# Rope's products, sums and low parts placed on other engines, in an attention and feed-forward kernel on eight cores

## The edit

- Rope: ScalarE's two crosswise copies are gone. VectorE multiplies the PSUM bank by the cosine, and, with two operations of 64 partitions, the other half of the bank by the sine table (whose signs are exchanged on the host). The bank is free when all three are done.
- Inside the steps the rope sum (`rotated`) and the low part (`qk_low`) are GpSimd's. At start-up they stay on VectorE.
- The high casts of the weights of the steps (except the last two `wq` halves) are ScalarE's; GpSimd waits for them and subtracts the low parts.
- `p_blocks`, `p_moved`, `pM_hi` and `pM_lo` have buffers of their own.
- TensorE: `times_v(s - 1, 6)` before `turn_p(s, 0)`, the first projection before `times_v(s, 1)`, the last head's scores after the value projection in full steps. In an even step the `wk` weights are split first. The other engines' calls follow this order.

```diff
-            todo += [("wo", n, 0), ("wo", n, 1), ("wk", n + 2, 0)]
+            todo += [("wk", n + 2, 0), ("wo", n, 0), ("wo", n, 1)]
...
+    high_on_act = [w for w in sum(step_splits, []) if w[:2] != ("wq", G)]
...
-        p_blocks, p_moved = (b[:, 1, :].rearrange("p (h k) -> p h k", h=H) for b in (rope_a, rope_s))
-        pM_hi, pM_lo = oT_hi, oT_lo
+        p_blocks, p_moved = sb("p_blocks", [P, H, P]), sb("p_moved", [P, H, P])
+        pM_hi, pM_lo = sb("pM_hi", [P, HP], F32R), sb("pM_lo", [P, HP], F32R)
...
@@ move, on SyncE
-                sp.wait_ge(rope_sum, step_rope(s - 1, 1) + 1)
@@ GpSimd
+            def rotated(r):
+                pool.wait_ge(rope_sin, r + 1)
+                nc.gpsimd.tensor_tensor(rope_a[:, r % 2, :], rope_a[:, r % 2, :], rope_s[:, r % 2, :], ALU.add)\
+                    .then_inc(rope_sum, 1)
+            def qk_low(r):
+                what, n, half = rope_order[r]
+                pool.wait_ge(qk_hi_done, r + 1)
+                src = rope_a[:, r % 2, :]
...
+                    nc.gpsimd.tensor_tensor(k_lo[dst], src, k_hi[dst].bitcast(F32), ALU.subtract)\
+                        .then_inc(qk_split, 1)
...
             for s in range(STEPS):
+                if before is not None and step_value(s - 1) is not None:
+                    rotated(before)
+                    qk_low(before)
+                if todo and not is_light(s):
+                    split(*todo.pop(0))
+                if more:
+                    norm(s + 1, 0)
+                    norm(s + 1, 1)
+                if todo and not is_light(s):
+                    split(*todo.pop(0))
+                if more:
+                    norm(s + 1, 2)
+                if first is not None:
+                    rotated(first)
+                    qk_low(first)
+                if has_moved(s):
+                    moved_low(s)
+                if more:
+                    norm(s + 1, 3)
+                if late is not None:
+                    rotated(late)
+                    qk_low(late)
...
@@ TensorE
                 if s:
                     times_v(s - 1, TV - 2)
+                    times_v(s - 1, TV - 1)
                 turn_p(s, 0)
-                if s:
-                    times_v(s - 1, TV - 1)
                 turn_p(s, 1)
...
-                times_v(s, 1)
                 if first is not None and s:
                     pe.wait_ge(y_added, s)
                     project(first)
+                times_v(s, 1)
                 turn_p(s, 3)
...
                 times_v(s, 2)
-                if more and not is_light(s):
-                    scores(s + 1, 3)
                 turn_p(s, 4)
                 if first is not None:
-                    pe.wait_ge(rope_cos, first + 1)
+                    pe.wait_ge(rope_sin, first + 1)
                     if value is not None:
                         project_v(value)
                     else:
                         project(second)
+                if more and not is_light(s):
+                    scores(s + 1, 3)
                 times_v(s, 3)
@@ ScalarE
-            def swap(r):
...
-                act.wait_ge(wo_ready, s)
-                nc.scalar.copy(pM_hi[:], rope_s[:, 1, :]).then_inc(pM_hi_done, 1)
+                act.wait_ge(o_ready, s)
+                nc.scalar.copy(pM_hi[:], moved_flat).then_inc(pM_hi_done, 1)
...
+            def split_high(kind, n, half):
...
+                act.wait_ge(*loaded((kind, n, half)))
+                nc.scalar.copy(hi, raw_weights((kind, n, half))).then_inc(w_high, 1)
@@ VectorE
-            def times_cos(r):
...
-            def times_sin(r):
...
+            def times_tables(r):
...
+                dve.wait_ge(proj_ready, r + 1)
...
+                nc.vector.tensor_tensor(to_cos, bank, cos, ALU.mult).then_inc(rope_cos, 1)
+                nc.vector.tensor_tensor(to_sin[upper], bank[lower], sin[lower], ALU.mult)
+                nc.vector.tensor_tensor(to_sin[lower], bank[upper], sin[upper], ALU.mult).then_inc(rope_sin, 1)
```

More of the change, by code:

```diff
@@ L128, in attention_ffn @@
     split_on_pool = [w for w in split_order if w not in split_first]
+    high_on_act = [w for w in sum(step_splits, []) if w[:2] != ("wq", G)]
+    high_on_pool = [w for w in split_on_pool if w not in high_on_act]
     ctx = ExitStack()
@@ L194, in attention_ffn @@
         stage_in = [sem("stage_in0"), sem("stage_in1")]
+        w_high = sem("w_high")
         w_hi_done, w_split = sem("w_hi_done"), sem("w_split")
@@ L380, in split @@
                 src = raw_weights((kind, n, half))
[L381 to L400, removed]
+                if (kind, n, half) in high_on_act:
+                    pool.wait_ge(w_high, high_on_act.index((kind, n, half)) + 1)
+                else:
+                    if kind == "wk" and n:
+                        pool.wait_ge(proj_ready, rope_at[("k", n - 1, 1)] + 1)
+                    if kind == "wv" and n:
+                        pool.wait_ge(v_proj, 4 * n)
+                    if kind == "wq" and n:
+                        pool.wait_ge(proj_ready, rope_at[("q", n - 1, half)] + 1)
+                    pool.wait_ge(*loaded((kind, n, half)))
+                    if kind == "wq" and n == G:
+                        pool.wait_ge(base_summed, half + 1)
+                    nc.gpsimd.tensor_scalar(hi, src, 1.0, 1.0, ALU.mult, ALU.mult).then_inc(w_hi_done, 1)
+                    pool.wait_ge(w_hi_done, high_on_pool.index((kind, n, half)) + 1)
                 a = lo.shape[1] // 2
@@ L405, in split, with add_ident @@
                     .then_inc(w_split, 1)
+            def add_ident(half):
+                src = raw_weights(("wq", G, half))
+                pool.wait_ge(*loaded(("wq", G, half)))
+                for j in range(2):
+                    diagonal = src[:, 2 * half + j, j * P:(j + 1) * P]
+                    ins = nc.gpsimd.tensor_tensor(diagonal, diagonal, ident[:], ALU.add)
+                ins.then_inc(base_summed, 1)
+            def rotated(r):
[6 more added lines that the diff above has]
+                src = rope_a[:, r % 2, :]
+                if what == "k":
+                    dst = (slice(None), n % 2, slice(half * BANK, (half + 1) * BANK))
+                    nc.gpsimd.tensor_tensor(k_lo[dst], src, k_hi[dst].bitcast(F32), ALU.subtract)\
+                        .then_inc(qk_split, 1)
+                else:
+                    dst = (slice(None), slice(2 * half, 2 * half + 2))
+                    nc.gpsimd.tensor_tensor(q_lo[dst], src.rearrange("p (h a t) -> p h a t", h=2, a=I),
+                                            q_hi[dst].bitcast(F32), ALU.subtract).then_inc(qk_split, 1)
             def norm(s, h):
@@ L462, in _ @@
             for s in range(STEPS):
+                more = s + 1 < STEPS
+                before, first, second = step_rope(s - 1, 1), step_rope(s, 0), step_rope(s, 1)
+                late = second if step_value(s) is None else None
                 todo = list(step_splits[s])
[L464 to L470, removed]
+                if before is not None and step_value(s - 1) is not None:
[20 more added lines that the diff above has]
+                    qk_low(late)
                 if s == STEPS - 2:
@@ L473, in _ @@
                     split_end(1)
+                    add_ident(0)
                     split(*todo.pop(0))
                     split_end(2)
+                    add_ident(1)
                 for w in todo:
@@ L535, in scores @@
                 else:
-                    pe.wait_ge(rope_cos, 3 + u)
+                    pe.wait_ge(rope_sin, 3 + u)
                     pe.wait_ge(v_split, 1 + u)
@@ L549, in turn_p @@
                 if k < 2:
-                    pe.wait_ge(rope_cos, 5 + k)
+                    pe.wait_ge(rope_sin, 5 + k)
                 else:
@@ L586, in times_wo @@
                 if step_rope(s, 1) is not None:
-                    pe.wait_ge(rope_cos, step_rope(s, 1) + 1)
+                    pe.wait_ge(rope_sin, step_rope(s, 1) + 1)
                 else:
@@ L697, in _ @@
             scores(0, 3)
-            pe.wait_ge(rope_cos, 1)
+            pe.wait_ge(rope_sin, 1)
             project_v(2)
-            pe.wait_ge(rope_cos, 2)
+            pe.wait_ge(rope_sin, 2)
             project_v(3)
@@ L847, in weights_high @@
                 nc.scalar.copy(weight(*w)[0][:, cut], raw_weights(w)[:, cut]).then_inc(first_hi_done, 1)
+            def split_high(kind, n, half):
+                hi, _, _ = weight(kind, n, half)
+                if kind == "wk":
+                    act.wait_ge(proj_ready, rope_at[("k", n - 1, 1)] + 1)
+                elif kind == "wq":
+                    act.wait_ge(proj_ready, rope_at[("q", n - 1, half)] + 1)
+                elif kind == "wv":
+                    act.wait_ge(v_proj, 4 * n)
+                elif n == G - 1:
+                    act.wait_ge(proj_ready, len(rope_order))
+                elif n:
+                    act.wait_ge(wo_ready, 2 * n)
```

(123 more changed lines are left out.)

12 lines of the change are left out of this document (6 added, 6 removed).

## What the kernel has to compute

```python
q = (hidden_states @ Wq.T).reshape(B, S, H, D).transpose(0, 2, 1, 3)
k = (hidden_states @ Wk.T).reshape(B, S, KV, D).transpose(0, 2, 1, 3)
v = (hidden_states @ Wv.T).reshape(B, S, KV, D).transpose(0, 2, 1, 3)
q = q * cos + _rotate_half(q) * sin     # _rotate_half: [-x2, x1]
k = k * cos + _rotate_half(k) * sin
...
scores = jnp.where(band[None, None], -jnp.inf, scores)
attn = jax.nn.softmax(scores, axis=-1)
out = jnp.einsum('bhqk,bhkd->bhqd', attn, v)
...
x = _layernorm(x + attention(x) , axis=-1)
x = _layernorm(x + ffn(x), axis=-1)     # base product, sparsemax router, low-rank experts
```

## Where the time went without the edit

| | before |
|---|---|
| time, median of 3 runs | 434.92 us (434.91 to 435.31) |
| the profiled execution, span of its slowest core | 433.0 us |
| PE (matmul) busy | 408.8 us, 94% |
| DVE (VectorE) busy | 315.8 us, 73% |
| ACT (ScalarE) busy | 219.7 us, 51% |
| POOL (GpSimd) busy | 266.8 us, 62% |
| chain that ended last, by engine | PE 64%, DVE 19%, ACT 9%, DMA 3%, POOL 2% |
| granted TensorE clock, mean of a core | 0.991 to 1.000 |

### One profiled run, no edit

How to read it: one execution, slowest core, us unless ns; L and a number is a source line. 1 busy time by engine, 2 the same in 40 slices (tenths; PEclk the granted TensorE clock), 3 DMA queues, 4 the chain that set the end, 5 groups by cost and what they waited for, 6 DMA issues and landing times.

```text
span 433.0 us, 6656 instructions; the slowest of 8 cores (431.7 to 433.0 us)
## 1 busy us (share of the span) xinstructions
PE 408.8 (94%) x2390; PEld 350.4 (81%) x2390; DVE 315.8 (73%) x591; ACT 219.7 (51%) x392; POOL 266.8 (62%) x238
## 2 busy tenths in 40 slices
PE   5989999999999999999999999999999998999995
PEld 2978988878887897878788788878978787788795
DVE  3599988767687676768766776876666787967754
ACT  4456474544546464454646445464645546647421
POOL 1496994745928576572838859281865948386900
PEclk9999999999999999999999999999999999999999
DMA  8942123211213223130223123221221311211001
GB/s 190 311 153 66 59 75 101 69 51 21 78 60 69 94 36 110 21 101 14 42 97 67 62 58 80 63 67 47 45 97 21 102 50 33 90 49 48 2 2 48
DMA packets 35297, 30.86 MB, mean 71 GB/s; under 512 B 26688, under 2 KB 27200, under 8 KB 35264
## 3 DMA queue, kind: packets, MB, share of 16 engines
q1 hardware_dynamic: 35264, 30.43, 25.3%
HBM read 27.01 MB, written 0.52 MB: 64 GB/s over the span
## 4 chain that ended last, share of the span: by engine, by line
PE 64%; DVE 19%; ACT 9%; DMA 3%; POOL 2%; issue 1%; SPq 0%; DVEq 0%
PE ps_m L482 7%; PE ps_m L484 6%; PE ps_m L483 6%; PE ps_t L556 6%; PE ps_s L482 5%; PE ps_s L484 5%; PE ps_s L483 5%; DVE rope_a L1028 5%; PE ps_o L580 3%; DVE p L1056 3%; PE ps_o L578 3%; PE ps_o L577 3%; PE ps_m L595 3%; PE ps_m L596 3%; ACT p L821 3%; PE ps_m L600 3%
## 5 line engine op out<-in xcount | busy, mean ns | idle before, releaser
L410 POOL TENSOR_SCALAR p<-p,row_inv 128x896 f32<-128x896 f32 x64 | 72.7, 1137 | 125.8 <-DVE row_inv L1064 125.8
L821 ACT ACTIVATE p<-p,neg_max 128x896 f32<-128x896 f32 x64 | 67.0, 1047 | 65.6 <-DVE neg_max L1059 65.3
L1069 DVE TENSOR_TENSOR pT_lo<-ps_t,pT_hi 128x512 fp32r<-128x512 f32 x101 | 68.8, 684 | 7.6 <-ACT pT_hi L827 7.5
L827 ACT CAST pT_hi<-ps_t 128x512 fp32r<-128x512 f32 x101 | 58.7, 583 | 20.2 <-PE ps_t L556 19.3
L1056 DVE CUSTOM_DVE_ANT_0 p<-ps_s,mask 128x896 f32<-128x896 f32 x64 | 68.7, 1074 | 0.0
L556 PE MATMUL ps_t<-ident,p 128*128 128x128 f32 x404 | 60.4, 272 | 0.0
L556 PEld LDWEIGHTS ps_t<-ident,p 128*128 128x128 f32 x404 | 49.7, 140 | 10.9 <-POOL p L410 0.4
L482 PE MATMUL ps_s<-k_hi,q_hi 128*128 128x512 f32 (+1 forms) x128 | 49.3, 385 | 0.3 <-DVE row_max L1056 0.3
L791 ACT COPY rope_s<-ps_m 64x512 f32<-64x512 f32 x27 | 15.7, 583 | 65.0 <-PE ps_m L484 65.0
L580 PE MATMUL ps_o<-pT_lo,v_hi 128*128 128x512 f32 x94 | 38.8, 413 | 10.4 <-DVE pT_lo L1069 10.4
L484 PE MATMUL ps_s<-k_hi,q_lo 128*128 128x512 f32 (+1 forms) x128 | 47.1, 368 | 0.0
(11 more groups left out here) (263 smaller groups left out, 1090.3 us busy)
## 6 DMA issues: line engine op xcount, KB each, us to landing
stage<-in_wq SPq DMA_DIRECT2D x18, 512.0 KB, 3.5
stage<-in_wo SPq DMA_DIRECT2D x16, 512.0 KB, 3.6
rope_s<-rope_a SPq DMA_DIRECT2D x176, 16.0 KB, 1.8
stage<-in_wk SPq DMA_DIRECT2D x8, 256.0 KB, 3.1
stage<-in_wv SPq DMA_DIRECT2D x4, 512.0 KB, 4.2
p<-in_xT SPq DMA_DIRECT2D x4, 256.0 KB, 6.6
p<-in_xT SPq DMA_DIRECT2D x2, 512.0 KB, 8.8
stage<-in_wv SPq DMA_DIRECT2D x2, 256.0 KB, 7.2
```

The costliest lines, as they stand in the source:

```text
L410: nc.gpsimd.tensor_scalar(p[:, s % 2, h, :], p[:, s % 2, h, :], row_inv[:, s % 2, h:h + 1], 1.0, ALU.mult, ALU.mult).then_inc(normed, 1)
L821: nc.scalar.activation(p[:, s % 2, h, :], p[:, s % 2, h, :], ACT.Exp, bias=neg_max[:, s % 2, h:h + 1], scale=SCALE, accum_out=row_sum[:, s ...
L827: nc.scalar.copy(pT_hi[:, k % 2, :], ps_t[:, k % 2, :]).then_inc(pT_hi_done, 1)
L1069: nc.vector.tensor_tensor(pT_lo[:, k % 2, :], ps_t[:, k % 2, :], pT_hi[:, k % 2, :].bitcast(F32), ALU.subtract).then_inc(pT_split, 1)
```

## Measured

Faster: a run takes 1.5% less time than it did.

The changed kernel takes 429.89 us (428.26 to 430.20, 4 runs), the kernel before 434.92 us (434.64 to 435.31). The ratio is 0.985, 95% interval 0.981 to 0.989: 5.0 us, 1.2%, faster by the medians. The profiled execution shows a span of 428.2 us where the one before had 433.0.

What follows compares the result with a forecast made beforehand. TensorE was taken to bound a full step of about 25.1 us, with 23.3 us of work and 1.8 of waiting. Regaining 1.2 us in each of 12 steps gives 14.4 us, hence 420.5 us, range 411 to 430.

Steps and rivals of the forecast that it cites:

- A full step is TensorE's: 23.3 us of work, 1.8 of waiting: Full steps of about 25.1 us: TensorE's matmuls and transposes sum to 23.3 us, leaving 1.8 us a step waiting on VectorE.
- 1.2 us of it comes back, 14.4 us in 12 steps: Full steps: 1.2 of the 1.8 us of TensorE waiting is regained in each of 12 steps, 14.4 us in all.
- The sine product costs 1.57 us and the sum 1.59: VectorE after a projection: cosine 0.69 us, sine product 1.57, sum 1.59, with low parts of P and V behind them.
- The bank is free after 2.1 us, and 2.3 us of other work covers that: After a projection: three VectorE products from PSUM free TensorE's bank after 2.1 us; two turns and two value tiles cover that.
- 3.1 us stand before the second projection: TensorE's new order puts 3.1 us of other work, instead of 1.8, between value projection and second projection, covering two evictions.
- The sum and the low parts leave VectorE, and GpSimd can bear them: Full steps: GpSimd takes four operations, 5.2 us, gives up two or three casts, and goes from 15.6 to about 18 busy.
- The way to slower that was named: GpSimd's in-order queue delays last head's normalisation or rope sum; 12 steps start 2.5 us late, about 443 us; slower 0.09.

## Afterwards

### Why the prediction was right in the full steps and wrong in the total

The forecast was 420.5 us, 14.4 below the kernel before; the measured time is 429.89, 5.0 below. The direction is right, and the size is a third.

The main cause of what was gained: VectorE's work on a step's first rope unit no longer holds up the low parts of P and V that TensorE needs. Before, a projection went through two ScalarE copies, then the cosine, then the last head's mask, and only then a sine product of 1.57 us and a sum of 1.59: 6.2 us from the start of the cosine to the end of the sum. TensorE waited 10.4 us in 14 waits for low parts of P; after, 1.5 us in two. The chain of waits through the steps 1 to 11 held about 13 us of the copies and 34 of the sine products and sums, but no low part of q or k and no operation of GpSimd. With TensorE's old order and the rope sum on VectorE both put back, cosine, sine products and sum take 2.9 us, and these steps still take 23.66 us on average, before 25.2.

Part of the old length was a meeting of engines. On a step's first unit GpSimd's cast and subtraction of weights lay over VectorE's sine product and sum, which took 3.16 us together; on the second unit, in most steps with nothing over them, they took 1.37. The difference, 1.8 us, is more than the 1.35 us that a step gained, so this meeting alone may account for the gain; no run tests it by itself. After the change the sine product reads PSUM and keeps its 0.69 us an operation, also under GpSimd's subtractions.

Which part of the change is needed for this is not shown. The run with both put back still keeps four things that were not put back alone: the sine product from PSUM without the copies, the last head's mask behind the low part of V, the weights' casts on ScalarE, and the low parts of q and k on GpSimd. The chain above speaks for the first two and against the last, but the casts' move also shifts GpSimd's work away from VectorE's, and that rival is open.

Point by point:

- *A full step is TensorE's: 23.3 us of work, 1.8 of waiting.* Right. It takes 23.85 us now, and between 23.66 and 23.85 in every variant; the chain of waits through steps 1 to 11 is now TensorE's alone, so further relief of VectorE has nothing to give there.
- *1.2 us of it comes back, 14.4 us in 12 steps.* Right, and a little more: 14.8 us in the 11 steps from 1 to 11, 1.35 a step. That 1.2 of the 1.8 would return was assumed and not derived.
- *The sine product costs 1.57 us and the sum 1.59.* Read rightly from one unit, but these are the prices with GpSimd over them; the second unit of the same step took 0.68 and 0.69. The forecast took them as fixed and did not name this meeting, which came back as a loss at start-up.
- *The bank is free after 2.1 us, and 2.3 us of other work covers that; 3.1 us stand before the second projection.* The 2.1 us were right; the 3.1 come to 3.0 by the forecast's own prices. The credit for the order was not right: with the old order of TensorE's work a step takes 23.8 us all the same.
- *The sum and the low parts leave VectorE, and GpSimd can bear them.* It can in a full step (16.75 us busy of 23.99, where about 18 was forecast). But with the sum back on VectorE a step takes the same 23.9 us, and the sum costs 0.83 us there on average (0.69 where GpSimd was idle) where it had taken 1.27. GpSimd's sum takes 1.3 us, and it lengthened the chain in step 12.
- *Hence 434.9 less 14.4 is 420.5.* This is the step that failed. The sum counted the full steps and put the change in the start-up, in step 12, in the light steps and at the end at nothing, without a reason. They lost 10 us: 5.2, 2.9, and 1.1, 0.5 and 0.4.
- The way to slower that was named, GpSimd's queue holding up the next step, was of the right kind in the wrong place: it does not come in the full steps, but once, in step 12, by way of ScalarE. With TensorE's old order the last head's normalised P does come 2.25 us late in step 12, but GpSimd had itself waited for VectorE's reciprocal, so it was not its queue.

The first loss is a meeting of two engines. At start-up VectorE's low parts of k and q, from two operands in SBUF, take 0.7 to 0.8 us alone, and 1.75 us where GpSimd subtracts at the same time. TensorE waits 2.7 to 3.6 us for them before the first scores on 7 of 8 cores (3.3 on the slowest), and on these its clock then falls to half (the granted clock is 0.51 for 3.4 us, that is 1.2 of 2.4 GHz). With GpSimd held back until they were done the kernel took 426.8 us, and 3.3 of the 5.0 us that the start-up had lost on the median core came back. The other 1.7 stay open. The Trainium skill, "SBUF — State Buffer", section "SBUF: two separate sides", says that VectorE with two inputs from SBUF and GpSimd use one pair of ports as an exclusive lock, so that the later one waits for the whole of the other's instruction. This trace agrees: the low part of k that began at 32.53 us ended at 34.29, after GpSimd's subtraction that ended at 33.74, and VectorE's products with one operand in PSUM keep their 0.69 us throughout.

The second is a chain through in-order queues. In step 12, the only one with two projections of q and no value, ScalarE's last query cast was put ahead of the cast of the output, and it waits 3.3 us for VectorE's late products and GpSimd's sum. TensorE stands still for 2.2 us, and again 7 of 8 cores fall to half the clock, which costs 1.5 us in step 13. With that one cast behind the output's, step 12 takes 23.4 us and not 26.1, no core's clock falls behind it, and the kernel took 425.0 to 426.4 us. With both mended it took 424.0 us: 5.9 of the 10 us that were lost came back.

The small losses in step 14 and at the end go at least in part with TensorE's new order: with the old one step 14 takes 15.4 us, with the new one 16.1.

### What to carry to other kernels

Price a change in every kind of stretch that runs its code, not only in the one it is for: here 11 steps gained 14.8 us and the stretches around them lost 10. When work moves to another engine's queue, look at what stands behind it in the steps that differ from the rest, and keep a cast that waits for a three-engine chain behind the one that TensorE needs next. Before an operation is moved, see why it is slow: compare its duration where another engine's work lies over it and where none does. When TensorE is the floor, undo the parts of a change one by one: two of the parts here (the order, the moved sum) gained nothing in the steps, and without both the kernel took 425.0 us.

### What was not expected of the hardware

- A wait of TensorE can cost more than itself. Behind the waits at start-up and in step 12 (3.3 and 2.2 us on the slowest core) the granted clock went to half on 7 of 8 cores each, for 3.4 us (6.8 at start-up on one core), and in step 13 this cost 1.5 us.
- The half clock does not always come, and does not always cost. With the wait of 2.2 us in step 12 left as it was and only the start-up mended, 4 of 8 cores had it; with that wait at 1.6 us or mended, none. With TensorE's old order it came on 6 of 8 cores inside step 12, and that step took 25.9 us with it and without. At start-up with GpSimd held back one core had it behind a wait of 1.0 us and another had none behind 2.4 us, so the length of that one wait does not decide it.
- Eight cores with the same instructions parted by 5.4 us in one execution (422.8 to 428.2 us), and by as much at the first output cast (69.8 to 75.2). In the kernel before they lay within 1.3 us. Whether GpSimd's subtractions met VectorE's at start-up differed from core to core: on core 3 neither low part was lengthened, on two cores one, on five both. With GpSimd held back the cores still part by 2.9 us at the first output cast, so this is not all of it.
- An operation of VectorE on 64 partitions takes as long as one on 128 (0.69 us for 512 columns from PSUM), and can write its result to the other half of the partitions. The swap is therefore free beside the product, but the product costs two operations.
